# Masked row minimum in one instruction, one loop over 31 head pairs, and a shifted rotation of five score banks in an attention stage

## The chip, the cores and the metric

The kernel runs on one core of one Trainium2 chip. The metric is the device time of the whole kernel in microseconds, as the median of repeated runs. Engines are named as the profile names them: PE is TensorE (matmuls and transposes), PEld its weight loads, DVE is VectorE, ACT is ScalarE, POOL is GpSimd, and SP issues most DMAs.

## The reference, cut to what matters

The input is `x` of shape (4, 1024, 256). The model is half a feed-forward step, attention, half a feed-forward step. Only the attention is touched by the change:

```python
q, k, v = split_heads(x @ Wq), split_heads(x @ Wk), split_heads(x @ Wv)   # 16 heads of 128
q, k = _apply_rope(q, cos, sin), _apply_rope(k, cos, sin)
scores = jnp.einsum('bhqd,bhkd->bhqk', q, k) / np.sqrt(128)
scores = jnp.where(causal, -1e30, scores)          # keys after the query are masked
attn = jax.nn.softmax(scores, axis=-1)
ctx = jnp.einsum('bhqk,bhkd->bhqd', attn, v)
x = x + ctx.transpose(0, 2, 1, 3).reshape(b, s, 2048) @ Wo
```

The softmax needs the largest score of each row before the exponentials are taken.

## The kernel before, in words

Three stages follow each other: `ffn_stage`, `attention_stage`, `ffn_stage`. The attention works through 32 pairs of heads (4 batch rows times 8 pairs, `NPAIR`). Each product of two float32 operands is made of three matmuls over a high and a low part (`passes`), so every operand has a `_hi` and a `_lo` tile.

A pair is worked in 16 steps `s`. A step is one block of 128 queries of one head (eight blocks a head, two heads). Because of the causal mask block `i` has 128(i+1) keys; they are cut into chunks of at most 512 keys (`chunks`). Blocks 0 to 3 have one chunk of 128, 256, 384 and 512 keys; blocks 4 to 7 have a chunk of 512 and a last one of 128, 256, 384 and 512 keys. That makes 24 chunks a pair (`NCHUNK`), 12 for each head: chunks 0 to 3 are steps 0 to 3, chunks 4 and 5 are step 4, and so on to chunks 22 and 23 in step 15.

A chunk goes this way, always in one bank of `ps_s` (PSUM, five banks of 512 columns):

1. PE makes the scores (`scores`, L1307), one step ahead of the rest: in step `s` it makes those of step `s+1`, and in step 15 chunk 0 of the next pair.
2. DVE takes the row maximum (`part_maxima`). For the last chunk of a step L1142 adds the mask to the last 128 columns in place and takes their maximum (the trace calls it CUSTOM_DVE_ANT_0, with a small instruction behind it that reads the accumulator), L1147 takes the maximum of the columns before them. For a first chunk of two L1147 takes all 512. L1153 reduces the one, two or three partial maxima to `neg_max`, after a wait on `part_done`.
3. ACT takes the exponential into `probs` (`exps`, L1033), with `neg_max` as bias.
4. PE transposes `probs` back into the same bank (`turn`, L1315, one transpose for 128 keys).
5. ACT copies the bank to `pt_hi` (L1040), DVE writes the rest to `pt_lo` (L1160) and so frees the bank.
6. PE multiplies by `v` into `ps_c` (`add_context`, L1326).

The bank of chunk `ci` is `ci % 5`. Since 24 is no multiple of 5, the order has a seam at the start of each pair: `bank_before(ci)` says whose `pt_lo` the scores of chunk `ci` wait for. In the kernel before that is chunk `ci-5`, but for chunks 0 to 3 chunk `ci-4` (20 to 23 of the pair before), and for chunk 4 chunk 19 of the pair before.

Between these, PE makes q, k and v of the next pair and the output projection in two more banks `ps_f` (`fill`, L1270 for v, L1279 for q and k; `fill_out`, L1295), in the order `FILLS`. DVE multiplies q and k by the rope tables (`products`, L1124 and L1125), ACT copies v (L1006), POOL rotates and splits, DVE adds the output to `x` (L1186), and ACT and DVE split the finished `ps_c` (L1047, L1165). Every engine's order is written out by hand in a function `body` for one pair, and all waits are semaphores whose counts are worked out from the pair number `n`.

PE, DVE, ACT and POOL share `batches`: an outer loop of three turns holds an inner loop of seven pairs ("middle") and a copy of the body for the eighth ("last"); behind it stand an inner loop of seven and one "final" copy. "last" differs from "middle" only in PE's wait for the next batch row's `xt`. SP has loops of its own.

## Time and profile before

| what | value |
|---|---|
| median of 3 runs | 2207.69 us (2207.21 to 2208.29) |
| the profiled execution, its own time | 2208.11 us |
| its span in the trace | 2206.3 us |
| PE busy | 2055.1 us, 93% |
| DVE busy | 1769.6 us, 80% |
| ACT busy | 1326.5 us, 60% |
| POOL busy | 1101.0 us, 50% |
| mean granted PE clock | 0.981 of full speed |

The span is cut into engine rows. A row of the timeline gives the start, the duration, the engine, the line of the kernel, what is written from what, the shape and the count of like instructions that were merged; in square brackets stands how long the engine had been idle and what ended that. Pipelined rows of one engine overlap: the next can start before the one before it has ended. The attention stage takes from about 130 to about 2100 us.

### The profile page before, as it was taken

The page shows a single profiled execution, that of the slowest core. Times are in us where ns is not written, and L with a number is a line of the kernel's source. Part 1 is how long each engine was busy: PE and PEld are TensorE (multiplying, and loading weights), DVE is VectorE, ACT ScalarE, POOL GpSimd, SP SyncE. Part 2 cuts the span into 40 slices and gives each one's busy share as a digit, 9 for nine tenths or more (in the row PEclk, how much of TensorE's full clock was granted, in tenths as well). Part 3 has the DMA queues.
Part 4 walks back from the last instruction along what each step waited for, and adds up shares of the span by engine and source line. Part 5 has one row for each costly group of instructions (what it writes and reads, how often), then busy time and mean ns, then how long its engine had stood idle before and what let it go on. Part 6 is the DMA issues. An engine that isn't in the chain of part 4 may idle for free. (4 is left out here: it accounts for less than half of the span.)

```text
span 2206.3 us, 49472 instructions
## 1 busy us (share of the span) xinstructions
PE 2055.1 (93%) x14448; PEld 1907.7 (86%) x14448; DVE 1769.6 (80%) x4804; ACT 1326.5 (60%) x3239; POOL 1101.0 (50%) x1080
## 2 busy tenths in 40 slices
PE   6859999999999999999999999999999999999868
PEld 6848888988889898888988899898889988898768
DVE  7867888888878888888878888888888888888666
ACT  5725666666656666666656666666666666666544
POOL 4435555455445555555445445555555455445133
PEclk9979999999999999999999999999999999999979
DMA  5562111111213111111212111111221111111054
GB/s 186 193 222 73 41 43 40 43 48 35 80 50 87 48 46 45 40 43 38 84 44 74 48 48 48 48 47 44 80 75 47 44 48 35 41 48 48 10 187 149
DMA packets 107735, 148.41 MB, mean 67 GB/s; under 512 B 10752, under 2 KB 71936, under 8 KB 106752
## 3 DMA queue, kind: packets, MB, share of 16 engines
q1 hardware_dynamic: 104768, 136.88, 21.9%
q10 hardware_dynamic: 2880, 10.49, 1.4%
q8 instruction: 40, 0.66, 0.1%
q14 instruction: 47, 0.39, 0.1%
HBM read 76.02 MB, written 20.97 MB: 44 GB/s over the span
## 5 line engine op out<-in xcount | busy, mean ns | idle before, releaser
L1033 ACT ACTIVATE probs<-ps_s,neg_max 128x512 f32<-128x512 f32 (+3 forms) x768 | 442.5, 585 | 336.9 <-DVE neg_max L1153 336.8
L965 POOL TENSOR_TENSOR qk_lo<-qk_raw,qk_hi 128x512 fp32r<-128x512 f32 x256 | 327.1, 1290 | 509.9 <-ACT qk_hi L1017 509.9
L1040 ACT ACTIVATE pt_hi<-ps_s 128x512 fp32r<-128x512 f32 (+3 forms) x768 | 348.1, 490 | 299.4 <-PE ps_s L1315 299.2
L1160 DVE TENSOR_TENSOR pt_lo<-ps_s,pt_hi 128x512 fp32r<-128x512 f32 (+3 forms) x768 | 403.0, 553 | 146.4 <-ACT pt_hi L1040 140.1
L1315 PE MATMUL ps_s<-idn,probs 128*128 128x128 f32 x2304 | 338.8, 274 | 3.3 <-ACT probs L1033 3.0
L1147 DVE TENSOR_REDUCE part_max<-ps_s 128x1 f32<-128x512 f32 (+3 forms) x640 | 333.9, 522 | 0.1
L1307 PE MATMUL ps_s<-qk_hi 128*128 128x512 f32 (+3 forms) x768 | 287.3, 374 | 39.4 <-DVE pt_lo L1160 38.4
L1326 PE MATMUL ps_c<-pt_hi,v_hi 128*128 128x512 f32 (+3 forms) x776 | 272.5, 351 | 23.7 <-DVE pt_lo L1160 23.7
L1315 PEld LDWEIGHTS ps_s<-idn,probs 128*128 128x128 f32 x2304 | 266.3, 140 | 18.0 <-ACT probs L1033 5.1
L1326 PE MATMUL ps_c<-pt_lo,v_hi 128*128 128x512 f32 (+3 forms) x776 | 269.0, 347 | 0.0
L1326 PE MATMUL ps_c<-pt_hi,v_lo 128*128 128x512 f32 (+3 forms) x776 | 268.8, 346 | 0.0
L1307 PE MATMUL ps_s<-qk_lo,qk_hi 128*128 128x512 f32 (+3 forms) x768 | 267.4, 348 | 0.0
L1307 PE MATMUL ps_s<-qk_hi,qk_lo 128*128 128x512 f32 (+3 forms) x768 | 265.4, 346 | 0.0
L971 POOL TENSOR_TENSOR v_lo<-v_raw,v_hi 128x1024 fp32r<-128x1024 f32 x64 | 153.6, 2400 | 161.1 <-ACT v_hi L1023 161.1
L1186 DVE SCALAR_TENSOR_TENSOR x<-ps_f,rden,x 128x256 f32<-128x256 f32 x520 | 225.9, 476 | 3.0 <-PE ps_f L1295 1.9
L1142 DVE CUSTOM_DVE_ANT_0 ps_s<-ps_s,msk 128x128 f32<-128x128 f32 x512 | 150.3, 294 | 96.7 <-PE ps_s L1307 74.4
L1307 PEld LDWEIGHTS ps_s<-qk_hi 128*128 128x128 f32 x768 | 145.9, 190 | 56.3 <-DVE pt_lo L1160 47.0
L958 POOL TENSOR_TENSOR qk_raw<-prod_a 128x256 f32<-128x256 f32 x256 | 189.4, 740 | 10.0 <-POOL qk_lo L965 6.9
L1124 DVE TENSOR_TENSOR prod_a<-ps_f,cs 128x512 f32<-128x512 f32 x256 | 176.8, 691 | 19.4 <-PE ps_f L1279 6.6
L959 POOL TENSOR_TENSOR rot<-prod_b 128x256 f32<-128x256 f32 x256 | 188.7, 737 | 0.0
L1326 PEld LDWEIGHTS ps_c<-pt_hi,v_hi 128*128 128x128 f32 x776 | 147.5, 190 | 43.5 <-DVE pt_lo L1160 28.5
L1125 DVE TENSOR_TENSOR prod_b<-ps_f,cs 128x512 f32<-128x512 f32 x256 | 174.3, 681 | 0.0
(120 smaller groups left out, 5736.3 us busy)
## 6 DMA issues: line engine op xcount, KB each, us to landing
qk_raw<-rot SPq DMA_DIRECT2D x256, 128.0 KB, 2.3
qk_raw<-qk_raw SPq DMA_DIRECT2D x128, 128.0 KB, 2.2
raw_q<-in_L_attn_Wq_dram SPq DMA_DIRECT2D x34, 256.0 KB, 2.5
raw_k<-in_L_attn_Wk_dram SPq DMA_DIRECT2D x34, 256.0 KB, 2.5
raw_v<-in_L_attn_Wv_dram SPq DMA_DIRECT2D x33, 256.0 KB, 2.6
raw_o<-in_L_attn_Wo_dram SPq DMA_DIRECT2D x32, 256.0 KB, 2.7
x<-x SPq DMA_DIRECT2D x16, 512.0 KB, 3.8
ffn_x_in<-in_L_attn_x_dram ACTq DMA_DIRECT2D x10, 512.0 KB, 4.5
```

Source lines behind the costliest of these rows:

```text
L958: pool.tensor_tensor(qk_raw[:, kind, 0, cols], prod_a[:, idx % 2, 0], prod_a[:, idx % 2, 1], ALU.subtract)
L959: pool.tensor_tensor(rot2[:, g % 2, 256 * (t % 2):256 * (t % 2) + 256], prod_b[:, idx % 2, 0], prod_b[:, idx % 2, 1], ALU.add).then_inc(ro ...
L965: pool.tensor_tensor(qk_lo[:, kind, h, toks], qk_raw[:, kind, h, toks], f(qk_hi[:, kind, h, toks]), ALU.subtract).then_inc(qk_lo_done, 1)
L1033: act.activation(probs[:, s % 2, CH * c:CH * c + k], ps_s[:, score_bank(ci), 0:k], ACT.Exp, bias=neg_max[:, s % 4:s % 4 + 1], accum_out=de ...
L1040: act.activation(pt_hi[i // 4][:, 4 * c:4 * c + k // P, P * (i % 4):P * (i % 4) + P], ps_s[:, score_bank(ci), 0:k].rearrange("p (j q) -> p ...
L1124: dve.tensor_tensor(prod_a[:, idx % 2], pair, cs[:, t], ALU.mult)
L1147: dve.tensor_reduce(part_max[:, s % 2, at:at + 1], ps_s[:, score_bank(ci), 0:k], AX.X, ALU.max)\
L1160: dve.tensor_tensor(pt_lo[i // 4][:, at[0], at[1]], ps_s[:, score_bank(ci), 0:k].rearrange("p (j q) -> p j q", q=P), f(pt_hi[i // 4][:, at ...
L1186: last = dve.scalar_tensor_tensor(out=x[:, t], in0=ps_f[:, bank("o", w, n, final), D * u:D * u + D], scalar=rden[:, h, t:t + 1], in1=x[:, ...
L1307: last = pe.matmul(ps_s[:, score_bank(ci), 0:k], q, kk, start=j == 0, stop=j == 2)
L1315: last = pe.transpose(ps_s[:, score_bank(ci), P * j:P * j + P], probs[:, s % 2, CH * c + P * j:CH * c + P * j + P], idn[:, :])
L1326: last = pe.matmul(ps_c[:, first:], a, b, start=j == 0 and m == 0, stop=j == final and m == 2)
```

## The change

It has three parts. The masked maximum becomes one minimum over the whole last chunk: the mask tile grows from 128 to 512 columns (zeros ahead of the triangle), DVE computes mask minus score in place for all columns of the chunk and takes their minimum, starting from the negated maximum of the first chunk where there is one, and writes it straight to `neg_max`. What is left in the bank is the negated score, so the exponential of that chunk takes a scale of -1. The loops of PE, DVE, ACT and POOL become one loop of 31 pairs and a "final" copy, the batch row being `n // PAIRS`, and PE waits for `xt` in every pair with a count that grows with `(n+1) // PAIRS`. The rotation of the score banks restarts at chunk 3.

```diff
+RING_START = 3
 def score_bank(ci):
-    return ci % SBANKS
+    return (ci - RING_START) % NCHUNK % SBANKS
 def bank_before(ci):
-    if ci >= SBANKS:
-        return ci - SBANKS
-    return max(c for c in range(NCHUNK) if score_bank(c) == score_bank(ci)) - NCHUNK
+    return max(c for c in range(-NCHUNK, ci) if score_bank(c) == score_bank(ci))
...
-        msk = sb("msk", [P, P])
+        msk = sb("msk", [P, CH])
...
-        part_max = sb("part_max", [P, 2, 4])
+        neg_part = sb("neg_part", [P, 2])
...
-            with eng.Fori(0, B - 1) as b:
-                with eng.Fori(0, PAIRS - 1) as p:
-                    body(b * PAIRS + p, b, "middle")
-                body(b * PAIRS + PAIRS - 1, b, "last")
-            with eng.Fori(0, PAIRS - 1) as p:
-                body((B - 1) * PAIRS + p, B - 1, "middle")
+            with eng.Fori(0, NPAIR - 1) as n:
+                body(n, n // PAIRS, "middle")
             body(NPAIR - 1, B - 1, "final")
...
-                                   bias=neg_max[:, s % 4:s % 4 + 1],
+                                   bias=neg_max[:, s % 4:s % 4 + 1], scale=-1.0 if c == len(chunks(s)) - 1 else 1.0,
...
-                if c == i // 4:
-                    dve.sem_inc(dve_own, 1)
-                    own = ps_s[:, score_bank(ci), k - P:k]
-                    dve.tensor_tensor_reduce(own, own, msk[:, :], 1.0, -3e38, ALU.add, ALU.max,
-                                             part_max[:, s % 2, at:at + 1]).then_inc(part_done, 1)
-                    at += 1
-                    k -= P
-                if k:
-                    dve.tensor_reduce(part_max[:, s % 2, at:at + 1], ps_s[:, score_bank(ci), 0:k], AX.X, ALU.max)\
-                       .then_inc(part_done, 1)
-                    at += 1
-                if c == i // 4:
-                    dve.wait_ge(part_done, parts[STEPS] * n + parts[s] + at)
-                    dve.tensor_reduce(neg_max[:, s % 4:s % 4 + 1], part_max[:, s % 2, 0:at], AX.X, ALU.max,
-                                      negate=True).then_inc(max_done, 1)
+                own = ps_s[:, score_bank(ci), 0:k]
+                if which < len(chunks(s)) - 1:
+                    dve.tensor_reduce(neg_part[:, s % 2:s % 2 + 1], own, AX.X, ALU.max, negate=True).then_inc(part_done, 1)
+                    return
+                smallest = 3e38
+                if which:
+                    dve.wait_ge(part_done, NT * n + parts[s])
+                    smallest = neg_part[:, s % 2:s % 2 + 1]
+                dve.sem_inc(dve_own, 1)
+                dve.tensor_tensor_reduce(own, own, msk[:, CH - k:CH], -1.0, smallest, ALU.add, ALU.min,
+                                         neg_max[:, s % 4:s % 4 + 1]).then_inc(max_done, 1)
...
-                        if kind == "q" and idx in (0, 2) and kind_of_body == "last":
-                            pe.wait_ge(xt_in[idx // 2], 32 * b + 64)
+                        if kind == "q" and idx in (0, 2):
+                            pe.wait_ge(xt_in[idx // 2], 32 * ((n + 1) // PAIRS) + 32)
```

With the new rotation chunk 0 waits for the `pt_lo` of chunk 19 of the pair before, chunk 1 for 20, chunk 2 for 21, chunk 3 for 23, chunks 4, 5 and 6 for chunks 0, 1 and 2 of their own pair, chunk 7 for chunk 22 of the pair before, and every later chunk for `ci-5`.

## Rows read from the trace of the kernel before

**Rows 1.** The page: busy time of each engine and share of the span.

```profile
PE 2055.1 (93%) x14448; PEld 1907.7 (86%) x14448; DVE 1769.6 (80%) x4804; ACT 1326.5 (60%) x3239; POOL 1101.0 (50%) x1080
```

**Rows 2.** PE's waits over the span: total us, times, longest.

```profile
PE ps_s L1307 <- DVE pt_lo L1160: 38.4, 35, 2.0
...
PE ps_c L1326 <- DVE pt_lo L1160: 23.7, 33, 2.2
```

**Rows 3.** Timeline of PE: scores of chunk 0 at six pair starts.

```profile
648.19 0.33 PE L1307 MATMUL ps_s<-qk_hi 128*128 128x128 f32 x1 [1.08 <-DVE pt_lo L1160]
711.39 0.33 PE L1307 MATMUL ps_s<-qk_hi 128*128 128x128 f32 x1 [1.09 <-DVE pt_lo L1160]
...
1010.89 0.33 PE L1307 MATMUL ps_s<-qk_hi 128*128 128x128 f32 x1 [1.08 <-DVE pt_lo L1160]
...
1070.79 0.33 PE L1307 MATMUL ps_s<-qk_hi 128*128 128x128 f32 x1 [1.08 <-DVE pt_lo L1160]
...
1130.79 0.33 PE L1307 MATMUL ps_s<-qk_hi 128*128 128x128 f32 x1 [1.08 <-DVE pt_lo L1160]
...
1193.39 0.33 PE L1307 MATMUL ps_s<-qk_hi 128*128 128x128 f32 x1 [1.08 <-DVE pt_lo L1160]
```

**Rows 4.** Timeline around the end of a pair, PE, DVE and ACT.

```profile
1066.22 1.02 DVE L1160 TENSOR_TENSOR pt_lo<-ps_s,pt_hi 128x512 fp32r<-128x512 f32 x2 [0.51 <-ACT pt_hi L1040]
...
1068.78 0.93 PE L1315 MATMUL ps_s<-idn,probs 128*128 128x128 f32 x7
...
1070.05 1.16 DVE L1160 TENSOR_TENSOR pt_lo<-ps_s,pt_hi 128x512 fp32r<-128x512 f32 x2 [0.31 <-ACT pt_hi L1040]
...
1072.86 0.60 ACT L1006 ACTIVATE v_raw<-ps_f 128x512 f32<-128x512 f32 x1 [1.12 <-PE ps_f L1270]
...
1072.94 1.06 PE L1315 MATMUL ps_s<-idn,probs 128*128 128x128 f32 x8
...
1074.93 1.28 DVE L1160 TENSOR_TENSOR pt_lo<-ps_s,pt_hi 128x512 fp32r<-128x512 f32 x2
...
1076.47 0.40 PE L1326 MATMUL ps_c<-pt_hi,v_hi 128*128 128x512 f32 x1
```

**Rows 5.** DVE and PE in steps 7 and 8.

```profile
982.14 0.29 DVE L1142 CUSTOM_DVE_ANT_0 ps_s<-ps_s,msk 128x128 f32<-128x128 f32 x1
...
982.70 0.69 DVE L1124 TENSOR_TENSOR prod_a<-ps_f,cs 128x512 f32<-128x512 f32 x1
...
984.91 0.27 PE L1315 MATMUL ps_s<-idn,probs 128*128 128x128 f32 x1
985.83 0.50 PE L1326 MATMUL ps_c<-pt_hi,v_hi 128*128 128x512 f32 x1 [0.65 <-DVE pt_lo L1160]
```

**Rows 6.** A row's maxima in step 2, and the k fill after it.

```profile
963.25 0.29 DVE L1142 CUSTOM_DVE_ANT_0 ps_s<-ps_s,msk 128x128 f32<-128x128 f32 x1
...
964.22 0.69 DVE L1124 TENSOR_TENSOR prod_a<-ps_f,cs 128x512 f32<-128x512 f32 x1
...
965.06 0.39 PE L1307 MATMUL ps_s<-qk_hi,qk_lo 128*128 128x512 f32 x1
965.57 0.38 PE L1279 MATMUL ps_f<-xt_hi,w_hi_k 128*128 128x256 f32 x1
```

**Rows 7.** Timeline of DVE at the outer loop's first return.

```profile
658.05 0.30 DVE L1142 CUSTOM_DVE_ANT_0 ps_s<-ps_s,msk 128x128 f32<-128x128 f32 x1 [3.27 <-issue]
```

**Rows 8.** Groups of DVE's instructions by shape, whole span: busy us, mean ns.

```profile
L1160 DVE TENSOR_TENSOR pt_lo<-ps_s,pt_hi 128x512 fp32r<-128x512 f32 x384 | 258.6, 687 | 80.4 <-ACT pt_hi L1040 77.3
L1142 DVE CUSTOM_DVE_ANT_0 ps_s<-ps_s,msk 128x128 f32<-128x128 f32 x512 | 150.3, 294 | 96.7 <-PE ps_s L1307 74.4 <-issue 18.4
L1160 DVE TENSOR_TENSOR pt_lo<-ps_s,pt_hi 128x128 fp32r<-128x128 f32 x128 | 35.9, 281 | 1.6 <-ACT pt_hi L1040 1.6
```

**Rows 9.** DMA queues, 648 to 712 us, the pair of that return.

```profile
q14 instruction: 8, 0.07, 0.3%
```

**Rows 10.** DMA queues, 1200 to 1550 us, inside the inner loop: all there is.

```profile
q1 hardware_dynamic: 12306, 15.77, 17.4%
```

More of the change, by code:

```diff
@@ L1125, in products @@
                 dve.tensor_tensor(prod_b[:, idx % 2], pair, cs[:, t, ::-1], ALU.mult).then_inc(prod_done, 1)
-            parts = [0]
-            for s in range(STEPS):
-                i = s % NT
-                parts.append(parts[-1] + (1 if i == 0 else 2 if i <= 4 else 3))
+            parts = [sum(len(chunks(r)) - 1 for r in range(s + 1)) for s in range(STEPS)]
             def part_maxima(n, s, which):
-                i = s % NT
                 ci, c, k = chunks(s)[which]
-                at = which
                 dve.wait_ge(scored, NCHUNK * n + ci + 1)
-                if c == i // 4:
-                    dve.sem_inc(dve_own, 1)
-                    own = ps_s[:, score_bank(ci), k - P:k]
-                    dve.tensor_tensor_reduce(own, own, msk[:, :], 1.0, -3e38, ALU.add, ALU.max,
-                                             part_max[:, s % 2, at:at + 1]).then_inc(part_done, 1)
-                    at += 1
-                    k -= P
-                if k:
-                    dve.tensor_reduce(part_max[:, s % 2, at:at + 1], ps_s[:, score_bank(ci), 0:k], AX.X, ALU.max)\
-                       .then_inc(part_done, 1)
-                    at += 1
-                if c == i // 4:
-                    dve.wait_ge(part_done, parts[STEPS] * n + parts[s] + at)
-                    dve.tensor_reduce(neg_max[:, s % 4:s % 4 + 1], part_max[:, s % 2, 0:at], AX.X, ALU.max,
-                                      negate=True).then_inc(max_done, 1)
+                own = ps_s[:, score_bank(ci), 0:k]
[9 more added lines that the diff above has]
+                                         neg_max[:, s % 4:s % 4 + 1]).then_inc(max_done, 1)
             def pt_low(n, s, ci, c, k):
@@ L1436, in constants @@
         "rope": np.ascontiguousarray(np.concatenate([table, table]), dtype=np.float32),
-        "mask": np.triu(np.full((P, P), NEG, np.float32), 1),
+        "mask": np.concatenate([np.zeros((P, CH - P), np.float32), np.triu(np.full((P, P), NEG, np.float32), 1)], axis=1),
         "ident": np.eye(P, dtype=np.float32),
```

## Prediction, made before the change was run

> **What bounds the kernel now.** I read the page first: PE is busy 93% of the span, DVE 80% [rows 1]. So the whole span can shrink only where PE stands idle, and DVE matters only where PE waits for it. The second view was the list of PE's waits. Two lines are large, both for `pt_lo`, the last act of DVE on a score bank: 38.4 us before scores and 23.7 us before context matmuls [rows 2]. The third view was the timeline, to see whether these waits are spread or fall in one place. They fall in one place each. PE starts chunk 0 of a new pair every 59.9 us (1010.89 to 1070.79), and each such start has 1.08 us of idle time ahead of it [rows 3]. The attention is therefore 32 nearly equal pairs, and I cost one pair. Its four kinds of idle time are these:
>
> - **A, the seam** (step 15, scores of chunk 0). The last seven transposes start at 1068.78; transposes follow each other every 0.11 us (eight of them take 1.06, of which the last one 0.27), so PE could go on at 1069.58, but starts at 1070.79: 1.21 us, in 31 pairs [rows 4].
> - **B, step 8**: the transpose of 984.91 is followed by `ps_c` at 985.83, where 985.02 was possible: 0.81 us [rows 5].
> - **C, step 3**: the first k fill starts at 965.57. The matmul ahead of it is 512 columns wide, and as the next row of PE starts about 0.16 before the one ahead ends (0.27 less 0.11), its 0.39 take up 0.23, and 965.29 was possible: 0.28 us [rows 6]. No wait is printed here, but the fill needs a `ps_f` bank that `prod_b` of the fill two before it frees.
> - **E, the outer loop's returns**: one pair took 63.2 us (648.19 to 711.39) instead of 59.9 [rows 3]. Inside it DVE stood 3.27 us with "issue" as the reason [rows 7], and PE had its longest wait before scores, 2.0 us [rows 2]. It is put down to a `pt_lo` that had long been written, so something else held PE.
>
> **Part one, the rotation.** Nothing is added; only who waits for whom changes. Chunk 0 waited for chunk 20, whose `pt_lo` is the first of the two at 1070.05. Now it waits for chunk 19, the second of the two at 1066.22, which end by 1067.24, 2.3 us before PE wants the bank [rows 4]. A goes away. What is late next? PE comes to step 15's transposes 1.21 us sooner, at 1071.73 instead of 1072.94. ACT had been idle for 1.12 us when it began the copy of v at 1072.86, so the exponentials of step 15 are through at 1071.74. Those of chunk 23 are wanted four transposes (0.45) after 1071.73, which leaves 0.44 us. ACT is also the engine that must follow: it was idle for the v fill and can take up the copy of v that much earlier, so its chain (v copy, exponential of chunk 0, `ctx_hi`, `pt_hi`) moves 1.12 where PE moves 1.21. The wait behind it is PE's context matmul at 1076.47, whose `pt_lo` ended at 1076.21; its slack falls from 0.26 to about 0.17 and does not vanish [rows 4]. The short distance of four banks now lies at chunks 3 to 6. Those steps have one short chunk each: chunk 4's scores are made in step 3 and wait for step 0's `pt_lo`, with two whole steps and three fills between, where at the seam there was not even one step. I cost it at nothing; if this cover were gone, a wait would appear in steps 3 and 4. Gain: 31 x 1.21 = 37.5 us.
>
> **Part two, the wide minimum.** Per pair it removes 16 reductions of L1153 and 12 of L1147, and widens 12 of the 16 instructions of L1142. What does a wide one cost? The trace has it at 128 columns alone: 294 ns. Its nearest kin, L1160, also reads PSUM and SBUF: 281 ns at 128 columns and 687 at 512 [rows 8]. With that slope the wide one is 294 + 406 = 700 ns. The other bound is twice the slope, 1106 ns, should the in-place write or the minimum halve the rate. The fixed parts of the two at 128 columns are nearly alike, and at twice the slope per column it would need a fixed part of only 24 ns, so I take 700. Below 700 only the end overlap could go; I see no reason for that.
>
> For a row of 512 keys DVE went from 963.25 to the next work at 964.22, 0.97 us [rows 6]. Now it is 700 ns less the overlap with the next instruction: 0.09, since two instructions of L1160 of 687 ns each take 1.28 together [rows 4, 8]. That makes 0.61 or 0.62, with the small accumulator read beside the next instruction, as in the kernel before. That is 0.35 less; at the upper bound 1.02, which is 0.05 more. For a row of 128 keys it went from 982.14 to 982.70, 0.56 us [rows 5], and now 0.29 - 0.09 = 0.20 or so: 0.35 less whatever the slope. So DVE gives back about 16 x 0.35 = 5.6 us a pair, nearly all of it where nobody waits. Where PE waits:
>
> - C: `prod_a` can start 0.35 earlier or more, and the stall is 0.28. It goes: 31 x 0.28 = 8.7 us (the last pair has no fill). At the upper bound it stays.
> - B: DVE is busy without a break from the row of chunk 12 (982.14) through both products and `ctx_lo` to the two `pt_lo` for which PE waits until 985.83 [rows 5]. One row of 128 keys lies in it, so B shrinks by 0.35 to 0.46: 31 x 0.35 = 10.9 us. It cannot shrink by what rows before 982.14 save, since the work ahead of them hangs on PE's transposes and ACT's copy.
>
> The exponential takes a scale, which changes nothing in its length that I can name from a row; ACT has 40% of its time free [rows 1]. The mask's one DMA is four times as large; it is issued in the prologue ahead of the eight fills of pair 0 and needed only behind them: nothing.
>
> **Part three, one loop.** E goes: the 63.2 us pair loses 3.3. There is one more such return; its pair took 62.6 us (1130.79 to 1193.39 [rows 3]), 2.7 more: 6.0 together. The instruction queues tell what E is: one of them moved 8 packets in the pair of the first return [rows 9], and none in 350 us of turns of the inner loop [rows 10]. So one body stays where it is, and only the jump back over two bodies had to fetch it again, while PE and DVE ran dry. The change adds two waits a pair on PE with a division in their count. PE waits on a computed count dozens of times a pair with no gap to be seen, so I give them nothing; at 0.1 us each, uncovered, it would be 6 us.
>
> A rule of the Trainium skill speaks against this part. "Advanced Engine Details and Errata", section "Sequencer and Instruction Queues", gives the instruction store as 32 KB, 128 KB on TensorE, in lines of 16 KB for 256 instructions, and "Runtime: NRT & Kernel Launch", section "Instruction fetch mechanics", says that a taken branch to a page outside the window stalls on a fetch. By that, a body too large for the store would stall at each of 30 returns, and the sum would be that of rival 1. PE's matmuls and loads, at most 903 a pair (14448 of each by 32 [rows 1]), would take 58 KB by the page's figure (an estimate), two bodies up to 116 KB without their waits, which would fit what the rows show: one body stays, two do not.
>
> **The sum.** 37.5 + 8.7 + 10.9 + 6.0 = 63.1 us. Against the profiled execution's own time of 2208.11 (0.4 above the median of the runs) that is 2145.0; a pair falls from 59.9 to 59.9 - 1.21 - 0.28 - 0.35 = 58.06 us. From the median, 2144.6. I predict 2145.
>
> **The rivals.**
>
> 1. *The single loop fetches its body on every return* (the other side). Price per return: 2.7 to 3.3 us, as E. Then E is not saved but paid 30 times: 2208.1 - 57.1 + 81 to 99 = 2232 to 2250. It decides from 57.1 / 30 = 1.9 us a return. For it: the loop now starts at another address and PE's body is a few instructions longer. Against: the same body ran at two addresses in two inner loops without a packet, and DVE's body becomes 28 instructions shorter. 4%.
> 2. *The seam's wait moves on.* If ACT and DVE do not follow PE at the start of a pair, PE stops at the context matmul of step 0, and only its slack of 0.26 is won: 31 x 0.95 = 29.5 us of A come back, 2174.5. For it: that slack is small, and 0.17 once ACT has moved. Against: ACT's idle 1.12 is idle time for PE itself. It decides where the chain moves less than 0.95. Partial forms lie between. 14%.
> 3. *The wide minimum costs 1106 ns.* C stays: 2153.7. 10%.
> 4. *B disappears.* The 0.46 that are left of it depend on a chain with no idle time; if it starts earlier than I think, 31 x 0.46 = 14.3 more: 2130.7. For it: rows saved before that chain. 12%.
>
> My own case, with all four terms, has 57%, and 3% are left for what I have not seen.
>
> **How the numbers follow.** The likeliest case gives 2145 and by itself 2138 to 2152 (two thirds of B's or C's term either way). The range reaches to rival 4 and over rival 3 and the partial forms of rival 2: 2129 to 2168. Left out are rival 1, the full form of rival 2, and the unseen, under 2 in 10. A change under 0.2% (4.4 us) can hardly be told from none in this kernel; all cases but rival 1 and half of the unseen are faster by far more: faster 0.94, within 0.2% 0.02, slower 0.04.
>
> **What the profile of the changed kernel would show.** Chunk 0's scores without idle time ahead of them, and pairs 58.1 us apart; PE's wait for `pt_lo` before scores down from 38.4 to a few us, and before `ps_c` from 23.7 to about 10. The wide L1142 at about 700 ns for 512 columns (1106 would be rival 3). No pair 2.7 us longer than its neighbours, and no packet of the instruction queues between the first pair and the last (some in every pair would be rival 1). DVE's busy time down by somewhat less than 5.6 us a pair, as overlaps count twice in it: to about 1620 us. A printed wait of PE in step 0 or step 15 would be rival 2. Wrong would be the whole sum if PE turned out not to set the pace between its waits, if for instance the granted clock, 0.981 in the mean before, fell under the denser work.

## The result and the profile after

The median fell from 2207.45 to 2138.43 us (2137.78 to 2139.55), a ratio of 0.969 with a 95% interval of 0.9673 to 0.9706. The forecast was 2145, so it was 6.6 us too high, inside its range. The profiled execution took 2139.55 us, its span 2137.8; by the profiled times the change is worth 68.6 us, and the sum said 63.1. In the changed kernel the scores are L1295, the transposes L1303, `ps_c` L1314, the fills L1283 (output), L1258 (v) and L1267 (q, k), `pt_lo` L1148, the wide minimum L1141, the reduction of a first chunk L1133, the products L1122 and L1123.

The busy times on the page, which answer to [rows 1]:

```profile
PE 2040.3 (95%) x14448; PEld 1903.0 (89%) x14448; DVE 1663.1 (78%) x3908; ACT 1325.3 (62%) x3239; POOL 1099.6 (51%) x1080
```

PE's busy time fell by 14.8 us, the span by 68.5: 53.7 of the gain are idle time of PE, as the forecast had it. The profile also shows a matmul behind a wait as longer (the first k fill 0.38 us before [rows 6], 0.28 in the rows of step 3 below), so part of a wait that goes was counted as busy time. DVE has 896 instructions less, 28 a pair, and 106.5 us less busy time.

PE's and PEld's waits over the span (engine, line, what it waited for: total us, times, longest), which answer to [rows 2]:

```profile
PE ps_c L1314 <- DVE pt_lo L1148: 11.5, 33, 2.2
...
PEld ps_f L1283 <- issue: 10.4, 31, 0.4
```

The line for scores, 38.4 us before, is gone from the list. That for `ps_c` went from 23.7 to 11.5. The second line is new: 31 times a weight load of the output fill stood idle, 0.34 us each in the mean.

PE's timeline at two pair starts, which answers to [rows 3, 4]:

```profile
979.12 0.93 PE L1303 MATMUL ps_s<-idn,probs 128*128 128x128 f32 x7
979.80 0.30 PE L1295 MATMUL ps_s<-qk_hi 128*128 128x128 f32 x1
...
1037.76 0.30 PE L1295 MATMUL ps_s<-qk_hi 128*128 128x128 f32 x1
```

Chunk 0's scores start while the last of the seven transposes is still under way, with no idle time, and the pairs are 57.96 us apart. From the first of the seven transposes to these scores it is 0.68 us, where it was 2.01 [rows 3, 4]: A gave 1.33.

PE in step 3, which answers to [rows 6]:

```profile
993.84 0.39 PE L1295 MATMUL ps_s<-qk_hi,qk_lo 128*128 128x512 f32 x1
994.07 0.28 PE L1267 MATMUL ps_f<-xt_hi,w_hi_k 128*128 128x256 f32 x1
994.18 0.28 PE L1267 MATMUL ps_f<-xt_lo,w_hi_k 128*128 128x256 f32 x1
```

The k fill starts 0.23 after the scores ahead of it instead of 0.51. Its second matmul follows after 0.11, where in the kernel before it followed after 0.22 (from 965.57):

```profile
965.79 0.28 PE L1279 MATMUL ps_f<-xt_lo,w_hi_k 128*128 128x256 f32 x1
```

So C gave 0.28 + 0.11: here the wait held up the matmul behind it too.

PE in steps 8 and 9, which answers to [rows 5]:

```profile
1013.19 0.27 PE L1303 MATMUL ps_s<-idn,probs 128*128 128x128 f32 x1
1013.75 0.50 PE L1314 MATMUL ps_c<-pt_hi,v_hi 128*128 128x512 f32 x1 [0.29 <-DVE pt_lo L1148]
...
1015.61 0.34 PE L1295 MATMUL ps_s<-qk_hi,qk_lo 128*128 128x384 f32 x1
1015.96 0.38 PE L1283 MATMUL ps_f<-w_hi_o,ctx_hi 128*128 128x256 f32 x1
```

`ps_c` starts 0.56 after the transpose where 0.11 was possible: B went from 0.81 to 0.45. But the output fill in step 9 starts 0.35 after the scores ahead of it, and matmuls of 384 columns follow each other every 0.17: a gap of 0.18 that the kernel before did not have, and the fill's second matmul is 0.09 late behind it. What it waits for stands on POOL, same stretch:

```profile
1013.83 0.74 POOL L957 TENSOR_TENSOR rot<-prod_b 128x256 f32<-128x256 f32 x1
1014.53 1.30 POOL L938 TENSOR_TENSOR w_lo_o<-raw_o,w_hi_o 128x512 fp32r<-128x512 f32 x1
```

POOL ends the low part of that quarter of the output weights at 1015.83, and PE starts 0.13 later. POOL had come to it without a pause from a rotation.

DVE's groups by shape, whole span (busy us, mean ns of one, idle time before them), which answer to the L1142 row of [rows 8]:

```profile
L1141 DVE CUSTOM_DVE_ANT_0 ps_s<-ps_s,msk,neg_part 128x512 f32<-128x512 f32 x64 | 48.3, 754 | 30.9 <-PE ps_s L1295 30.9
L1141 DVE CUSTOM_DVE_ANT_0 ps_s<-ps_s,msk 128x512 f32<-128x512 f32 x64 | 44.5, 695 | 0.3
...
L1141 DVE CUSTOM_DVE_ANT_0 ps_s<-ps_s,msk,neg_part 128x128 f32<-128x128 f32 x64 | 22.7, 355 | 29.1 <-PE ps_s L1295 28.7 <-issue 0.3
L1141 DVE CUSTOM_DVE_ANT_0 ps_s<-ps_s,msk 128x128 f32<-128x128 f32 x64 | 18.7, 292 | 0.9 <-issue 0.9
```

The wide minimum takes 695 ns over 512 columns (700 was taken). With a tile as start value it takes about 60 more, at 128 columns as at 512.

DMA queues from 290 to 1950 us, which answers to [rows 9, 10]:

```profile
q1 hardware_dynamic: 68264, 87.78, 19.9%
q14 instruction: 2, 0.02, 0.0%
```

Two instruction packets in 1660 us: the body of the single loop stays where it is.

### The profile page after: what moved, and what is told of

Its sections match the earlier page's. It is cut to its first block and busy times, and to the rows that moved or that the text cites. A ratio compares the mean times of both kernels' runs of the same rounds, so it can differ in the third digit from the quotient of the medians.

```text
span 2137.8 us, 48080 instructions
## 1 busy us (share of the span) xinstructions
PE 2040.3 (95%) x14448; PEld 1903.0 (89%) x14448; DVE 1663.1 (78%) x3908; ACT 1325.3 (62%) x3239; POOL 1099.6 (51%) x1080
## 5 line engine op out<-in xcount | busy, mean ns | idle before, releaser
L1148 DVE TENSOR_TENSOR pt_lo<-ps_s,pt_hi 128x512 fp32r<-128x512 f32 (+3 forms) x768 | 403.2, 553 | 206.6 <-ACT pt_hi L1038 200.9
L1303 PE MATMUL ps_s<-idn,probs 128*128 128x128 f32 x2304 | 338.7, 274 | 2.5 <-ACT probs L1031 2.4
L1295 PE MATMUL ps_s<-qk_hi 128*128 128x512 f32 (+3 forms) x768 | 283.0, 368 | 1.9 <-DVE pt_lo L1148 1.0
L1314 PE MATMUL ps_c<-pt_hi,v_hi 128*128 128x512 f32 (+3 forms) x776 | 272.3, 351 | 11.5 <-DVE pt_lo L1148 11.5
L1303 PEld LDWEIGHTS ps_s<-idn,probs 128*128 128x128 f32 x2304 | 266.3, 140 | 16.9 <-ACT probs L1031 3.8
L1314 PE MATMUL ps_c<-pt_lo,v_hi 128*128 128x512 f32 (+3 forms) x776 | 268.8, 346 | 0.0
L1314 PE MATMUL ps_c<-pt_hi,v_lo 128*128 128x512 f32 (+3 forms) x776 | 268.6, 346 | 0.0
L1295 PE MATMUL ps_s<-qk_lo,qk_hi 128*128 128x512 f32 (+3 forms) x768 | 267.3, 348 | 0.0
L1295 PE MATMUL ps_s<-qk_hi,qk_lo 128*128 128x512 f32 (+3 forms) x768 | 265.1, 345 | 0.0
L1122 DVE TENSOR_TENSOR prod_a<-ps_f,cs 128x512 f32<-128x512 f32 x256 | 176.0, 688 | 40.5 <-PE ps_f L1267 34.1
L956 POOL TENSOR_TENSOR qk_raw<-prod_a 128x256 f32<-128x256 f32 x256 | 189.2, 739 | 10.4 <-POOL qk_lo L963 6.9
L1141 DVE CUSTOM_DVE_ANT_0 ps_s<-ps_s,msk,neg_part 128x128 f32<-128x128 f32 (+3 forms) x256 | 141.8, 554 | 65.7 <-PE ps_s L1295 59.6
L1314 PEld LDWEIGHTS ps_c<-pt_hi,v_hi 128*128 128x128 f32 x776 | 147.2, 190 | 31.4 <-DVE pt_lo L1148 16.3
L1123 DVE TENSOR_TENSOR prod_b<-ps_f,cs 128x512 f32<-128x512 f32 x256 | 174.3, 681 | 0.0
L1133 DVE TENSOR_REDUCE neg_part<-ps_s 128x1 f32<-128x512 f32 x256 | 173.0, 676 | 0.0
L1283 PE MATMUL ps_f<-w_hi_o,ctx_hi 128*128 128x256 f32 x520 | 163.5, 314 | 3.2 <-DVE ctx_lo L1153 2.7
```

Of the source, the lines that this page charges most:

```text
L956: pool.tensor_tensor(qk_raw[:, kind, 0, cols], prod_a[:, idx % 2, 0], prod_a[:, idx % 2, 1], ALU.subtract)
L1122: dve.tensor_tensor(prod_a[:, idx % 2], pair, cs[:, t], ALU.mult)
L1123: dve.tensor_tensor(prod_b[:, idx % 2], pair, cs[:, t, ::-1], ALU.mult).then_inc(prod_done, 1)
L1148: dve.tensor_tensor(pt_lo[i // 4][:, at[0], at[1]], ps_s[:, score_bank(ci), 0:k].rearrange("p (j q) -> p j q", q=P), f(pt_hi[i // 4][:, at ...
L1295: last = pe.matmul(ps_s[:, score_bank(ci), 0:k], q, kk, start=j == 0, stop=j == 2)
L1303: last = pe.transpose(ps_s[:, score_bank(ci), P * j:P * j + P], probs[:, s % 2, CH * c + P * j:CH * c + P * j + P], idn[:, :])
```

## The experiments

Each ratio is against runs of the kernel before in the same session (medians 2206.4 to 2208.1). "Pair" is the usual distance between the scores of chunk 0 on PE: 59.90 before, 57.95 after.

### rot_only: the kernel before with the new rotation alone

```diff
+RING_START = 3
-    return ci % SBANKS
+    return (ci - RING_START) % NCHUNK % SBANKS
...
-    if ci >= SBANKS:
-        return ci - SBANKS
-    return max(c for c in range(NCHUNK) if score_bank(c) == score_bank(ci)) - NCHUNK
+    return max(c for c in range(-NCHUNK, ci) if score_bank(c) == score_bank(ci))
```

> Only the bank rotation is changed in the kernel before. My theory: the seam's wait (1.21 us in 31 pairs) goes and nothing else moves, so pairs fall from 59.9 to 58.6 us (0.1 more because the matmul behind a stall had been late too), the two outer returns stay 2.7 to 3.3 us longer: 2208 - 38 to 41 = 2167 to 2170 us. Rival (the wait moves on, ACT and DVE do not follow PE): about 29 us of it come back, 2197 us.

2168.69 us, ratio 0.9832 (0.9816 to 0.9849); pair 58.66. The seam gives 1.33 a pair, as in the changed kernel, but the pair is only 1.24 shorter. No wait took its place in step 0 or 15, and none stands before the scores of the chunks with the short distance; the 0.10 that is missing is in step 3, where C grew:

```profile
772.76 0.39 PE L1308 MATMUL ps_s<-qk_hi,qk_lo 128*128 128x512 f32 x1
773.36 0.39 PE L1280 MATMUL ps_f<-xt_hi,w_hi_k 128*128 128x256 f32 x1 [0.21 <-DVE prod_b L1126]
```

It is 0.60 from the scores to the k fill, 0.51 before, and now the wait is printed. Counted from chunk 0, ACT's copy of v, DVE's `ctx_lo` and everything of DVE behind it up to `prod_b` come 0.07 to 0.09 later than in the kernel before: these engines followed PE by that much less. The two pairs with an outer return took 63.13 and 61.66 us, 4.5 and 3.0 above their neighbours, where it had been 3.3 and 2.7. PE's timeline at the first of them:

```profile
639.83 0.27 PE L1316 MATMUL ps_s<-idn,probs 128*128 128x128 f32 x1
643.28 0.38 PE L1308 MATMUL ps_s<-qk_hi 128*128 128x256 f32 x1 [3.17 <-DVE pt_lo L1161]
...
644.44 0.28 PE L1280 MATMUL ps_f<-xt_hi,w_hi_q 128*128 128x256 f32 x1
644.57 0.35 PE L1280 MATMUL ps_f<-xt_lo,w_hi_q 128*128 128x256 f32 x1
644.72 0.42 PE L1280 MATMUL ps_f<-xt_hi,w_lo_q 128*128 128x256 f32 x1
644.94 0.42 PE L1280 MATMUL ps_f<-xt_hi,w_hi_q 128*128 128x256 f32 x1
```

and the windows view behind it (the columns after the stretch are busy time of PE, PEld, DVE, ACT and POOL with counts, the granted clock, the DMA share and GB/s):

```profile
644.00:650.00 6.00, 6.00 (x31) 5.53 (x30) 3.10 (x10) 1.25 (x4) 1.63 (x2) 0.72 0.02 5
```

PE stands 3.17 us, goes on at 0.12 us for 256 columns, and 1.3 us later falls to 0.21: from the 2.4 GHz level of its clock towards the 1.2 GHz one, with a mean granted clock of 0.72 over those 6 us. So this return costs more than its gap. At the other one, which cost 3.0, PE stood 3.25 us and the granted clock of the pair was 1.00. In the kernel before the gaps were 1.97 and 1.76, in pairs that cost 3.3 and 2.7: part of each had been covered by the wait of the seam.

### wide_only: the kernel before with the wide minimum alone

The part of the change in `part_maxima`, with its mask of 512 columns and the scale of the exponentials:

```diff
-                    dve.tensor_reduce(neg_max[:, s % 4:s % 4 + 1], part_max[:, s % 2, 0:at], AX.X, ALU.max,
-                                      negate=True).then_inc(max_done, 1)
...
+                dve.tensor_tensor_reduce(own, own, msk[:, CH - k:CH], -1.0, smallest, ALU.add, ALU.min,
+                                         neg_max[:, s % 4:s % 4 + 1]).then_inc(max_done, 1)
```

> Only the wide minimum is put into the kernel before (old loops, rotation starting at chunk 0). My theory: the wait in step 8 falls from 0.81 to about 0.45 us and the one in step 3 (0.28) goes, while a small new wait of PE for the output weights (0.18 in the changed kernel) may appear: 2208 - 15 to 22 = 2186 to 2193 us. Rival (the saved DVE time helps everywhere, 5.6 us a pair shared with PE): under 2170 us. Rival (the wide minimum is hidden altogether and only the rotation gave the gain): 2208 us.

2188.03 us, ratio 0.9916 (0.9899 to 0.9933); pair 59.30, in the nested loop and in the flat one behind it alike. Step 8 waits 0.45, step 3 no longer waits, the seam still waits 1.21, and the new gap in step 9 is there with this part alone. PE's and PEld's waits:

```profile
PE ps_s L1299 <- DVE pt_lo L1152: 38.4, 35, 1.9
...
PE ps_c L1318 <- DVE pt_lo L1152: 11.6, 33, 2.2
PEld ps_f L1287 <- issue: 10.4, 31, 0.4
```

### loop_only: the kernel before with the single loop alone

```diff
-            with eng.Fori(0, B - 1) as b:
-                with eng.Fori(0, PAIRS - 1) as p:
-                    body(b * PAIRS + p, b, "middle")
-                body(b * PAIRS + PAIRS - 1, b, "last")
-            with eng.Fori(0, PAIRS - 1) as p:
-                body((B - 1) * PAIRS + p, B - 1, "middle")
+            with eng.Fori(0, NPAIR - 1) as n:
+                body(n, n // PAIRS, "middle")
...
-                        if kind == "q" and idx in (0, 2) and kind_of_body == "last":
-                            pe.wait_ge(xt_in[idx // 2], 32 * b + 64)
+                        if kind == "q" and idx in (0, 2):
+                            pe.wait_ge(xt_in[idx // 2], 32 * ((n + 1) // PAIRS) + 32)
```

> Only the loops are changed. My theory: the two pairs of 62.6 and 63.2 us become 59.9, all else stays: 2202 us, with no instruction packets between the pairs. Rival (a division in the count of PE's wait costs something at each pair): 0.1 to 0.2 us a pair more, 2205 to 2208 us.

2196.17 us (2194.39 to 2199.76), ratio 0.9955 (0.9938 to 0.9971): more than the 6 us expected. From chunk 0 of pair 1 to that of pair 31 it saves 8.4 us. All its pairs take 59.81; in the kernel before only those of the second, flat loop do, while those of the nested loop take 59.91. So besides the two returns the nested loop cost 0.1 us a pair, 2.4 us in 24 pairs. The computed wait for `xt` shows no price.

The trace of the kernel before shows where the 0.1 lies. DVE's register work at the head of a turn takes 160 ns in the nested loop (L805) and 74 in the flat one (L808); the view of a source line gives the count, the shortest, median and longest duration in ns and the first and last start:

```profile
L805 DVEq FUSED_REGOPS  x21: 160/160/165, 167.3 to 1499.8; - x21
L808 DVEq FUSED_REGOPS  x7: 74/74/80, 1619.5 to 1978.4; - x7
```

In loop_only it takes 62. Behind it DVE's row of step 2 starts 7.16 us after chunk 0 in a nested pair and 7.06 in a flat one, all of DVE's work up to `prod_b` of step 3 is 0.10 later, and so is PE's k fill, the only place where the two kinds of pair differ by more than 0.01 on PE. So the 0.1 is a part of C, and the wide minimum takes it away as well: in wide_only the nested pairs cost nothing more than the flat ones.

### ring12: the changed kernel with the short bank distance at another chunk

```diff
-RING_START = 3
+RING_START = 12
```

> The changed kernel with the rotation restarting at chunk 12, so that the short distance of four banks lies at the scores of chunks 12 to 15, of which chunk 12's are made at the start of step 7 and wait for the first of step 6's two chunks. My theory: PE stops there about 0.5 us (it would take up the bank at 8.6 us behind the pair's fourth quarter, 0.5 before that pt_lo is done), but DVE and ACT are the ones that are late for step 8's wait anyway, so that wait gives back about 0.4 of it: 2138 + 3 = 2138 to 2146 us. Rival (a short distance costs what it cost at the seam, wherever it lies): + 31 x 1.21 = 2176 us. Rival (any place but the seam is as good as the fourth chunk): 2138 us with no printed wait before scores.

2144.16 us, ratio 0.9718 (0.9702 to 0.9734); pair 58.11. Now PE waits 0.53 us ahead of the scores of chunk 12, at the seam between the two heads:

```profile
PE ps_s L1295 <- DVE pt_lo L1148: 13.0, 34, 0.5
```

With the next matmul it is 0.64 late there. Only 0.16 of it reaches the pair: step 8's wait falls from 0.45 to 0.24 and the gap of step 9 closes. Here waits that follow each other on PE cover one another.

### two_bodies: the changed kernel with two copies of the body in the loop

```diff
-            with eng.Fori(0, NPAIR - 1) as n:
-                body(n, n // PAIRS, "middle")
+            with eng.Fori(0, (NPAIR - 2) // 2) as g:
+                body(g * 2, g // (PAIRS // 2), "middle")
+                body(g * 2 + 1, g // (PAIRS // 2), "middle")
+            body(NPAIR - 2, B - 1, "middle")
```

> The changed kernel with two copies of the pair's body in the loop, 15 turns, and one copy behind it ahead of the final one; the work is the same. My theory of the outer loop's cost (a jump back over more code than stays in the instruction store fetches it again): each of the 14 returns costs 2.7 to 3.3 us, 2138 + 38 to 46 = 2176 to 2184 us, with instruction packets at each return. Rival (the cost came from the outer loop's register work, not from the code's length): 2138 us and no packets.

2205.54 us (2195.54 to 2212.31), ratio 0.9991 (0.9974 to 1.0008): the whole gain is gone. The mechanism is as expected, its size is not, as the result lies some 20 us above the range given. The 14 pairs with a return take 62.82 us in the mean (61.1 to 64.0), 4.86 more than the others, not 2.7 to 3.3. Its instruction queues over the span (packets, MB, share):

```profile
q8 instruction: 148, 2.42, 0.5%
q14 instruction: 164, 1.34, 0.2%
```

The changed kernel has 15 and 19 there, the kernel before 40 and 47. So a turn of two pairs moves (148 - 15)/14 = 9.5 packets of 16 KB on one queue and (164 - 19)/14 = 10.4 of 8 KB on the other. Not all of them belong to the jump: the pair from 345.80 to 403.75, which has no return in it and takes 57.95 us, has

```profile
q8 instruction: 3, 0.05, 0.4%
q14 instruction: 3, 0.02, 0.1%
```

and pays nothing for them. PE at one return:

```profile
409.75 0.57 PE L1297 MATMUL ps_s<-qk_hi 128*128 128x256 f32 x1 [2.80 <-DVE pt_lo L1150]
```

The mean idle gap of PE is 3.08 us a return; the other 1.8 are the clock. The windows view of three pairs with a return (length, busy times, granted clock, DMA share and GB/s) shows it:

```profile
888.57:949.64 61.07, 57.92 (x412) 53.74 (x410) 46.08 (x108) 37.20 (x95) 31.34 (x30) 1.00 0.18 45
1129.60:1192.58 62.98, 59.24 (x412) 55.06 (x410) 46.48 (x108) 37.42 (x95) 31.29 (x30) 0.97 0.28 77
1007.60:1071.64 64.04, 60.46 (x412) 56.19 (x410) 46.42 (x108) 37.42 (x95) 31.29 (x30) 0.95 0.19 50
```

Of the 14 such pairs three keep a granted clock of 1.00 and cost 3.1 to 3.4 us, the gap and little else; six at 0.97 cost 4.8 to 5.0; five at 0.95 cost 5.7 to 6.1. So at the full clock a return costs about what was expected here, and the clock behind it, 1.8 us in the mean and 25 in 14 returns, is what the range missed.

### two_bodies_seam: two copies of the body, and the old seam with its wait

The same edit as in two_bodies, and

```diff
-RING_START = 3
+RING_START = 0
```

> Two copies of the pair's body in the loop as in the run before, but with the rotation restarting at chunk 0, so that the seam's wait of 1.21 us is back. In the run with the shifted rotation a return cost 4.9 us in the mean, and in the kernel before 2.7 and 3.3. My theory: the seam's wait stood ahead of the return and the fetch ran beside it, so with the seam back a return costs 4.9 - 1.2 = 3.5 to 3.9 us more than an ordinary pair, and the whole costs less than 30 x 1.24 us more than the shifted one: 2205.5 + 37 - 14 x 1.2 = 2226 us. Rival (the return costs 4.9 us whatever stands ahead of it, more code simply takes longer): 2205.5 + 37 = 2243 us.

2216.33 us, ratio 1.0039 (1.0025 to 1.0053), where 2226 was expected if the seam covers 1.2 us of a return and 2243 if it covers nothing. The usual pair is 59.29, and a return costs 2.51 us instead of 4.86, with the same 148 and 164 packets. PE's idle gap at a return is 1.70 us instead of 3.08, and the mean granted clock of the whole kernel is 0.981 against 0.972. The same pairs sorted by their clock: ten at 1.00 cost 1.9 to 2.2 us and four at 0.97 cost 3.6 to 3.8. At the same clock the seam's wait thus covers about 1.2 of a return, what it is long; the rest of the 2.35 comes from the granted clock, which fell at four returns instead of eleven.

### hybrid and hybrid2: the wide minimum in some steps only

The changed kernel with the maxima of the kernel before in all steps but a few:

```diff
 def part_maxima(n, s, which):
+    if s not in WIDE:
+        return old_maxima(n, s, which)
```

`WIDE` is (3, 8) in hybrid and (3, 5, 8) in hybrid2, and the exponential's scale is -1 in these steps only.

> The changed kernel with the old maxima (mask and maximum of 128 columns, maximum of the rest, reduction of the parts) in 14 of the 16 rows, and the wide minimum only in the rows of step 3 and step 8, ahead of the two places where PE waited. My theory: nothing else of DVE's saved time counts, so 2138 to 2141 us, though DVE is busy 100 us longer. Rival (the other rows' shorter maxima count too): up to 14/16 of some 20 us back, 2150 us or more.

> The hybrid (old maxima but for the rows of steps 3 and 8) with the wide minimum also in the row of step 5. The hybrid's pairs were 58.12 us against 57.95 with all rows wide, and its trace shows the scores of chunk 9 (384 columns, made in step 5) late by about 0.13 us, behind the pt_lo of chunk 4. My theory: that is the place, DVE's row of step 5 stands ahead of that pt_lo, and pairs fall to 57.98 to 58.02 us, the whole by 3 to 4 us under the hybrid: 2142 us. Rival (the 0.17 is spread over all rows): 1/14 of it, no change, 2146 us.

hybrid took 2146.13 us, ratio 0.9727 (0.9711 to 0.9743), pair 58.12, against 2138 to 2141 expected: two steps do not give the whole gain. The pair is 0.17 longer than that of the changed kernel, and PE loses it in step 5, ahead of the scores of chunk 9. The changed kernel there:

```profile
1639.51 0.28 PE L1283 MATMUL ps_f<-w_hi_o,ctx_lo 128*128 128x256 f32 x1
1639.62 0.34 PE L1295 MATMUL ps_s<-qk_hi 128*128 128x384 f32 x1
1639.80 0.34 PE L1295 MATMUL ps_s<-qk_lo,qk_hi 128*128 128x384 f32 x1
```

and hybrid:

```profile
1641.82 0.28 PE L1311 MATMUL ps_f<-w_hi_o,ctx_lo 128*128 128x256 f32 x1
1641.97 0.44 PE L1323 MATMUL ps_s<-qk_hi 128*128 128x384 f32 x1
1642.25 0.34 PE L1323 MATMUL ps_s<-qk_lo,qk_hi 128*128 128x384 f32 x1
```

From the fill to the second matmul of the scores it is 0.29 in the one and 0.43 in the other: 0.14, too little for a bracket in the timeline. hybrid2 took 2142.46 us, ratio 0.9709 (0.9693 to 0.9725), pair 57.98, as expected. So a fourth wait, D, lay in step 5, 0.13 a pair, and the wide minimum in the row of step 5 is what takes it away. The other 13 rows of a pair give PE no more than 0.03 us.

### scale2: one piece of DVE's work moved out of step 7

```diff
-                    if s == 7 and kind_of_body != "final":
+                    if s == 2 and kind_of_body != "final":
                         scale_q(n + 2)
```

> The changed kernel with DVE's scaling of the q weights moved from step 7 (inside the unbroken chain ahead of step 8's wait) to step 2, where DVE has idle time. Its 0.42 us instruction takes 0.33 of the chain. My theory: the wait of 0.45 in step 8 falls to 0.12, and PE comes 0.33 sooner to step 9, where it then waits for POOL's split of the output weights (0.18 now), which follows the products on DVE and is not made earlier by as much: between 0 and 10 us, I expect 2138 - 3 = 2135 us. Rival (the chain is DVE's alone and nothing is behind it): 2138 - 10 = 2128 us.

2141.25 us, ratio 0.9701 (0.9685 to 0.9718), pair 58.00: 6 more than expected, and no gain over the changed kernel. Step 8's wait did fall from 0.45 to 0.24, but the gap in step 9 grew from 0.18 to 0.41. POOL again, in scale2:

```profile
1016.27 0.74 POOL L957 TENSOR_TENSOR rot<-prod_b 128x256 f32<-128x256 f32 x1
1016.97 1.29 POOL L938 TENSOR_TENSOR w_lo_o<-raw_o,w_hi_o 128x512 fp32r<-128x512 f32 x1
```

and PE's list names it now:

```profile
PE ps_f L1283 <- POOL w_lo_o L938: 7.5, 31, 0.3
```

### pool_order and both_moves: POOL splits the output weights before it rotates step 7's products

```diff
-                    if s in QKV_FILLS and QKV_FILLS[s][0] != "v" and kind_of_body != "final":
+                    if s in QKV_FILLS and QKV_FILLS[s][0] != "v" and kind_of_body != "final" and s != 7:
                         rotate(n + 1, QK_ORDER.index(QKV_FILLS[s]))
...
                             weight_lo(
...
+                    if s == 7 and kind_of_body != "final":
+                        rotate(n + 1, QK_ORDER.index(QKV_FILLS[s]))
```

> The changed kernel with POOL's split of the output weights ahead of step 7's rotation and nothing else. My theory: PE's wait of 0.18 us in step 9 goes and the wait of 0.45 in step 8 stays: 57.75 us a pair, 2138.4 - 6 to 7 = 2132 us. Rival (that gap is not POOL's doing): 2138 us.

> As scale2, and POOL splits the output weights in step 7 ahead of that step's rotation instead of behind it (1.4 us earlier). My theory: both waits go, 0.33 and 0.18 us in 31 pairs: 2138 - 16 = 2122 us. Rival (the later rotation delays qk_hi, qk_lo or the products and a wait appears there): no gain over scale2, 2128 to 2138 us.

pool_order (this edit alone) took 2132.15 us, ratio 0.9659 (0.9643 to 0.9675), pair 57.69, as expected. POOL splits the weights first in that stretch:

```profile
1011.00 1.29 POOL L938 TENSOR_TENSOR w_lo_o<-raw_o,w_hi_o 128x512 fp32r<-128x512 f32 x1
```

The gap in step 9 and its line in PEld's waits are gone, and step 8's wait stays at 0.45. both_moves (with scale2's edit) took 2126.22 us, ratio 0.9633 (0.9616 to 0.9649), pair 57.50: 4 us more than the 2122 expected, because 0.24 of step 8's wait is left and not 0.12. Still, scale2's move is now worth 5.9 us, where alone it was worth nothing.

### three_moves: DVE's products of step 7 behind its `pt_lo` as well

On top of both_moves:

```diff
-                    if s in QKV_FILLS and QKV_FILLS[s][0] != "v" and kind_of_body != "final":
+                    if s in QKV_FILLS and QKV_FILLS[s][0] != "v" and kind_of_body != "final" and s != 7:
                         products(n + 1, QK_ORDER.index(QKV_FILLS[s]))
...
                     for work in chunks(s):
                         pt_low(n, s, *work)
+                    if s == 7 and kind_of_body != "final":
+                        products(n + 1, QK_ORDER.index(QKV_FILLS[s]))
```

> As both_moves, and DVE makes step 7's rope products behind that step's two pt_lo instead of ahead of ctx_lo. What is left of step 8's wait is 0.24 us, and the chain ahead of it starts with these products, which wait for PE's q fill. They are needed by the out fill of step 9 only, some 1.2 us after they would end. My theory: 0.24 to 0.3 us a pair, 2126 - 8 = 2118 us. Rival (the products are late for POOL's rotation, for step 9's bank or hold up the row of step 9): no gain or a loss, 2126 us or more.

2121.28 us (2120.14 to 2122.99), ratio 0.961 (0.9594 to 0.9627), pair 57.35. It is the fastest kernel of the case, 17.2 us below the change and 86 below the kernel before. Of the 0.24 that was left of step 8's wait 0.15 is gone, less than the whole of it that was expected, so the result is 3 us above the 2118. Busy times on its page:

```profile
PE 2030.3 (96%) x14448; PEld 1902.0 (90%) x14448; DVE 1658.7 (78%) x3908; ACT 1326.0 (63%) x3239; POOL 1103.9 (52%) x1080
```

## Why the prediction was right, point by point

**The sum.** From chunk 0 of pair 1 to that of pair 31 it went from 1802.7 to 1738.6 us: 64.1 of the 68.6. The forecast for these 30 periods was 30 x 1.84 + 6.0 = 61.2. Per pair, 59.90 to 57.95:

| term | forecast | measured | shown by |
|---|---|---|---|
| A, seam | 1.21 | 1.33 in place; rot_only alone gets 1.24 | rows of both kernels, rot_only |
| B, step 8 | 0.35 | 0.36 | wide_only |
| C, step 3 | 0.28 | 0.40 in the nested loop, 0.30 in the flat one | wide_only |
| D, step 5 | not seen | 0.13 | hybrid, hybrid2 |
| step 9 | not seen | -0.26 | wide_only, pool_order |
| nested loop | not seen | no term of its own: 0.10 of C | loop_only, wide_only |
| two returns | 3.3 and 2.7 in all | the same in place | loop_only |

The terms add up to 1.96 a pair against the measured 1.95. That the forecast was so near is in part luck: A and C were each 0.12 too small and D was missed, 0.37 together, and the missed gap of step 9 takes back 0.26. The single parts, measured alone in that region, save 35.8, 16.5 and 8.4 us, 60.7 together. What is missing to 64.1 has two sources. With the seam gone the returns cost 7.5 in place of 6.0 (rot_only), and in wide_only 7.3, so the loop saves more beside the other parts: 2.8 us. And C stands in all three: rot_only loses 0.10 a pair at it, which the changed kernel does not, while loop_only and wide_only both count the 0.10 of the nested loop: 0.7 us.

The last 4.5 us lie ahead of pair 1 and behind pair 31. There the profiled executions of the kernels tried differ among themselves (pair 1 starts between 224.65 and 228.68 us), so they can't be given to a cause and stay open.

**A** was right in place and 0.12 too small: the scores start only 0.03 behind the last transpose, where 0.11 was taken. In the changed kernel nothing takes its place, but the rotation alone would not have had that for nothing. The forecast had ACT's chain follow by 0.09 less than PE and set this against the slack at step 0's context matmul, which held. It ran on through DVE to `prod_b` and cost 0.10 in step 3 (rot_only); the wide minimum hides it. So rival 2 falls as it was put, and a small form of it, at another place, is true of the rotation alone. ring12 shows the other half of the argument, that the place of the short distance counts: at chunk 12 there is no such cover.

**B and C** were right in place. B is right to 0.01 us; C is 0.28 in place, and the matmul behind it adds 0.11, which the forecast left out. Rival 3 (1106 ns) falls with 695 ns. Rival 4 falls too, 0.45 of B was left: rows saved ahead of the chain do not start it earlier.

**The term that was mis-sized** is B's 10.9 us. The wait shrank as forecast, but DVE was the only engine looked at behind it. When PE came sooner to step 9, POOL's `w_lo_o` was late by 0.18, and the matmul behind it by 0.09. So of B's 0.36 a pair 0.10 was left, 3 us in 31 pairs. pool_order takes away exactly this gap and gains 6.3 us; wide_only shows that the wide minimum alone brings it. The views of before had been read for PE's waits and for what DVE does behind them; POOL's order, at 50% busy, was never laid beside step 9. D, 4 us in 31 pairs, was missed because its wait was below what the timeline prints.

**E** was right in kind. The forecast read its price off the pair in place, but the seam's wait of 1.21 stood beside it and covered part, and the granted clock fell in one of the two pairs (0.97 and 1.00 over the pairs of 63.2 and 62.6); two_bodies_seam against two_bodies shows both, with 2.51 against 4.86. The point from which rival 1 decides, 1.9 us a return, is thus passed by either number, and two_bodies shows what rival 1 would have been: no gain at all. It did not come, as the body of the single loop is fetched no more (2 packets in 1660 us). The rule of the Trainium skill that was weighed in the prediction ("Advanced Engine Details and Errata", section "Sequencer and Instruction Queues": code is kept in lines of 16 KB) agrees with the trace of two_bodies for one instruction queue, whose packets are 2.42 MB / 148 = 16 KB each; those of the other are 1.34 MB / 164 = 8 KB. The other one ("Runtime: NRT & Kernel Launch", section "Instruction fetch mechanics": a taken branch to a page outside the window stalls on a fetch) agrees too: it stalls with two bodies and not with one.

**Smaller readings.** DVE's busy time was forecast near 1620 us and is 1663.1. The instructions removed and widened took 390.8 us by their groups, those in their place take 268.3: 3.8 us a pair less, where 5.6 was forecast. The 5.6 were time between starts, so they held the pauses ahead of the last small reductions too (17.6 us in all, 0.55 a pair), and they left out the 60 ns of a start value (8 a pair, 0.48); some 0.8 of the difference isn't accounted for. As overlaps count once, the engine's busy time fell by 106.5. The wait for scores did not fall to "a few us" but left the list. Packets, pair lengths (57.95 for 58.06) and the clock (0.983 after 0.981) came as forecast.

**Open.** Which engine sets the price of a return is told apart only in part. PE and DVE both stop, each on its own. In the kernel before DVE starts again at 658.05 [rows 7], 4.7 us after PE at

```profile
653.38 0.58 PE L1307 MATMUL ps_s<-qk_hi 128*128 128x256 f32 x1 [1.97 <-DVE pt_lo L1160]
```

so PE did not wait for DVE there. That DVE's longer stop costs PE nothing is not shown. Why the granted clock falls at some returns and not at others, with gaps of much the same length, stays open too.

## What to carry to other kernels

When a stall of the pacing engine shrinks, lay the order of every engine beside the next step, the half-idle ones too: here POOL, 50% busy, was the next to be late, and one move that looked worthless (scale2, 0 us) was worth 6 once the other was made. Where waits stand in a row on one engine, ask whether they cover one another (ring12, two_bodies_seam): the price of one, read in place, holds only while its neighbours stand; the order in which they are removed decides which edit seems to pay. And a hand-written body can be doubled in a loop only if the return is paid: look for packets of the instruction queues in steady state.

## What the runs showed of the hardware that was not expected

- A loop over two copies of the body fetches code in each turn, about 9.5 packets of 16 KB and 10.4 of 8 KB. The 3 and 3 of them in a pair without a return cost nothing; the jump back costs 3.1 to 3.4 us where the granted clock stays at 1.00, 4.86 in the mean, and 2.51 if PE has a wait of 1.2 us there anyway (two_bodies, two_bodies_seam). One copy costs nothing.
- A gap of about 3 us can be followed by a stretch at the lower clock. At one return of rot_only PE goes on at 0.12 us for 256 columns and is at 0.21 some 1.3 us later, with a mean granted clock of 0.72 over 6 us. In two_bodies the granted clock falls at 11 of 14 returns, which makes 1.8 of the mean price of 4.86.
- The minimum with a tile as start value takes 355 and 754 ns at 128 and 512 columns, with a constant 292 and 695: about 60 ns more at either width.
- DVE's register work at the head of a loop turn takes 160 ns in a loop of two levels and 74 in a flat one (the kernel before), and it reaches PE where PE waits for the chain behind it: 0.1 us a pair.
